# A graph network kernel: key gathers in a loop of six tiles with copied indices, instead of written-out batches of twelve

## The diff under test

The batch is six tiles (`KB`) instead of twelve. The batches are no longer written out but stand in a loop whose count follows the edges: two batches ("sides") in each of `batches2` turns, and one batch is asked for ahead. The offsets for a batch are copied to `kidx` and the indirect DMAs take them from there. The two key buffers have a tile of their own outside the ring. The score goes over three temporaries per side, at addresses that the loop computes. The key table of layer 2 is one number wide instead of four. The wait for the ring ahead of the first gather is gone.

```diff
-KB = 4 * PAIRS_STEP
-KBATCHES = 2 * NPAIR // KB
+KB = 2 * PAIRS_STEP
-    keys = {l: nc.dram_tensor(f"keys{l}", [R * NP_, 4], F32).ap() for l in (1, 2)}
+    keys = {l: nc.dram_tensor(f"keys{l}", [R * NP_, HEADS[l]], F32).ap() for l in (1, 2)}
...
-                def ask_keys(n):
-
-                    for t in range(n * KB, (n + 1) * KB):
-                        nc.gpsimd.indirect_dma_start(kb[:, n % KSEMS, t % KB, 0:4], None, keys[l], bass.IndirectOffsetOnAxis(idxr[:, t:t + 1], 0)).then_inc(k_in[l][n % KSEMS], 16)
...
-                pool.wait_ge(g_in[l - 1], 2 * RING * groups + (RING + 1))
+                batches2 = (bnd[NT] + (2 * PAIRS_STEP - 1)) // (2 * PAIRS_STEP)
+
+                def ask_keys(side, batch, n):
+
+                    nc.gpsimd.tensor_copy(kidx[:, side, :], idxr[:, ds(batch * KB, KB)]).then_inc(k_ix, 1)
+                    pool.wait_ge(k_ix, n)
+                    pool.sem_inc(turn, 1)
+                    for s in range(KB):
+                        nc.gpsimd.indirect_dma_start(kb[:, side, s, 0:H], None, keys[l], bass.IndirectOffsetOnAxis(kidx[:, side, s:s + 1], 0)).then_inc(k_in[l][side], 16)
+
+                def score(side, g):
+
+                    batch = 2 * g + side
+                    pool.wait_ge(k_in[l][side], 16 * KB * g + 16 * KB)
+                    nc.gpsimd.tensor_tensor(atmp[:, side, 0:KB * H].rearrange("p (c h) -> p c h", h=H), qs[:, ds(batch * (KB * H), KB * H)].rearrange("p (c h) -> p c h", h=H), kb[:, side, :, 0:H], ALU.add).then_inc(k_used[l], 1)
+                    pool.wait_ge(k_used[l], batch + 1)
+                    pool.sem_inc(turn, 1)
+
+                    nc.gpsimd.tensor_scalar(btmp[:, side, 0:KB * H], atmp[:, side, 0:KB * H], 0.0, SLOPE, ALU.min, ALU.mult).then_inc(b_used[l], 1)
+                    nc.gpsimd.tensor_scalar(ctmp[:, side, 0:KB * H], atmp[:, side, 0:KB * H], 0.0, None, ALU.max).then_inc(b_used[l], 1)
+                    pool.wait_ge(b_used[l], 2 * batch + 2)
+                    nc.gpsimd.tensor_tensor(al[:, ds(batch * (KB * H), KB * H)], btmp[:, side, 0:KB * H], ctmp[:, side, 0:KB * H], ALU.add).then_inc(al_step[l], PAIRS_STEP)
...
-                ask_keys(0)
-                ask_keys(1)
+                ask_keys(0, 0, kix_count + 1)
                 pool.wait_ge(qs_ready, l)
-                for n in range(KBATCHES):
-                    score(n)
-                    if n + 2 < KBATCHES:
-                        ask_keys(n + 2)
+                with pool.Fori(0, batches2) as g:
+                    ask_keys(1, 2 * g + 1, kix_count + (2 * g + 2))
+                    score(0, g)
+                    ask_keys(0, 2 * g + 2, kix_count + (2 * g + 3))
+                    score(1, g)
...
-                dve.wait_ge(al_step[l], NPAIR)
+                dve.wait_ge(al_step[l], 6 * batches2)
```

More of the change, by code:

```diff
@@ L40 @@
 NPAIR = R * NT * PAIRS_STEP
-KB = 4 * PAIRS_STEP
-KBATCHES = 2 * NPAIR // KB
-KSEMS = 3
-assert KBATCHES * KB == 2 * NPAIR
+KB = 2 * PAIRS_STEP
 SPREAD = 6
@@ L167, in gnn_kernel @@
         idxs = sb("idxs", [P, 2 * RING], I32)
+        kidx = sb("kidx", [P, 2, 2 * PAIRS_STEP], I32)
         rmask = sb("rmask", [P, T, R], BF16)
@@ L184, in gnn_kernel @@
         mx = sb("mx", [P, NT, 4])
+        kb = sb("kb", [P, 2, 2 * PAIRS_STEP, 4])
         qs = etmp[:, 0:T * 4]
         me = qs
-        low = sb("low", [P, KB * 4])
+        atmp = sb("atmp", [P, 2, KB * 4])
+        btmp = sb("btmp", [P, 2, KB * 4])
+        ctmp = sb("ctmp", [P, 2, KB * 4])
         z = sb("z", [P, 4])
@@ L190, in gnn_kernel @@
         qe = ringf[:, 0:T * R * 4]
-        kb = ringf[:, T * R * 4:T * R * 4 + KSEMS * KB * 16].rearrange("p (a t c) -> p a t c", a=KSEMS, c=16)
         s_x = [sem(f"s_x{i}") for i in range(4)]
@@ L245, in gnn_kernel @@
         qs_ready = sem("qs_ready")
-        k_in = {l: [sem(f"k_in{l}_{i}") for i in range(KSEMS)] for l in (1, 2)}
-        k_sum = {l: sem(f"k_sum{l}") for l in (1, 2)}
-        k_low = {l: sem(f"k_low{l}") for l in (1, 2)}
+        k_in = {l: [sem(f"k_in{l}_{i}") for i in range(2)] for l in (1, 2)}
+        k_used = {l: sem(f"k_used{l}") for l in (1, 2)}
+        k_ix = sem("k_ix")
         al_step = {l: sem(f"al_step{l}") for l in (1, 2)}
         nm_step = {l: sem(f"nm_step{l}") for l in (1, 2)}
+        b_used = {l: sem(f"b_used{l}") for l in (1, 2)}
         m_chain = {l: sem(f"m_chain{l}") for l in (1, 2)}
@@ L345, in _ @@
                         sp.dma_start(keys[l][r * NP_:(r + 1) * NP_, :].rearrange("(t p) h -> p t h", p=P),
-                                     kst[:, r, :, :]).then_inc(s_keys, 16)
+                                     kst[:, r, :, 0:HEADS[l]]).then_inc(s_keys, 16)
                 for r in range(R):
@@ L401, in _ @@
             nc.gpsimd.tensor_tensor(dinv[:, :], deg[:, :], half[:, :], ALU.pow).then_inc(dinv_ready, 1)
-            groups = (bnd[NT] + (RING - 1)) // RING
             rest = (bnd[NT] + (RING - 1 - RING * FIXED)) // RING
@@ L429, in _ @@
             nc.gpsimd.tensor_tensor(rstd[:, :], vare[:, :], half[:, :], ALU.pow).then_inc(rstd_ready, 1)
+            kix_count = 0
             for l in (1, 2):
                 H = HEADS[l]
-                def ask_keys(n):
-                    for t in range(n * KB, (n + 1) * KB):
-                        nc.gpsimd.indirect_dma_start(kb[:, n % KSEMS, t % KB, 0:4], None, keys[l], bass.IndirectOffsetOnAxis(idxr[:, t:t + 1], 0)).then_inc(k_in[l][n % KSEMS], 16)
[L438 to L447, removed]
@@ L449, in _ @@
-                pool.wait_ge(g_in[l - 1], 2 * RING * groups + (RING + 1))
-                pool.sem_inc(turn, 1)
-                pool.wait_ge(s_keys, 16 * R * l)
-                ask_keys(0)
-                ask_keys(1)
-                pool.wait_ge(qs_ready, l)
-                for n in range(KBATCHES):
-                    score(n)
-                    if n + 2 < KBATCHES:
-                        ask_keys(n + 2)
+                batches2 = (bnd[NT] + (2 * PAIRS_STEP - 1)) // (2 * PAIRS_STEP)
@@ new lines, in _ @@
+                pool.wait_ge(s_keys, 16 * R * l)
+                ask_keys(0, 0, kix_count + 1)
+                pool.wait_ge(qs_ready, l)
+                with pool.Fori(0, batches2) as g:
[3 more added lines that the diff above has]
+                    score(1, g)
+                pool.wait_ge(k_in[l][0], 16 * KB * batches2 + 16 * KB)
+                pool.sem_inc(turn, 1)
@@ L459, in _ @@
+                kix_count = kix_count + (2 * batches2 + 1)
                 for side in range(2):
```

## The program it belongs to

```python
xr = einsum('nd,rdf->rnf', x, W)              # 3 relations, three projections of all nodes
oi, oj = xr[etype, dst], xr[etype, src]       # per edge
qi, kj = oi @ q, oj @ k                       # per edge and head: a query and a key number
alpha = leaky_relu(qi + kj, 0.2)              # the score of the edge
m = segment_max(alpha, dst)
e = exp(alpha - m[dst])
z = segment_sum(e, dst)
out = segment_sum((e / z[dst])[:, :, None] * oj, dst) + b
```

## The kernel as it stood

| | before |
|---|---|
| median of 3 executions | 1988.29 us |
| lowest, highest | 1986.4, 2007.78 us |
| profiled execution, its span | 1995.59 us, 1993.7 us |
| TensorE busy | 1615.3 us (81%) |
| GpSimd busy | 1052.7 us (53%) |
| VectorE busy | 1002.6 us (50%) |
| key gathers (L436) | 360, 380.8 us busy, mean 1058 ns |
| mean granted TensorE clock | 0.862 |

### Profiler output for the unedited kernel

The page is one execution under the profiler, slowest core; times in us unless marked ns, Lnnn a source line. Parts: engine busy times, 40 slices in busy tenths (PEclk is TensorE's granted clock), DMA queues, the critical chain, the costliest instruction groups (busy, mean ns, idle before and its releaser), DMA issues.

```text
span 1993.7 us, 27502 instructions
## 1 busy us (share of the span) xinstructions
PE 1615.3 (81%) x6616; PEld 950.6 (48%) x6620; DVE 1002.6 (50%) x2491; ACT 180.3 (9%) x355; POOL 1052.7 (53%) x1190
## 2 busy tenths in 40 slices
PE   5897969999938997898998787567364899889997
PEld 4764635455426554565544443344131456445453
DVE  8589643444404888886778655033121334222232
ACT  1110111111100110010001112100000101000000
POOL 2573456655443788871777443337767100266664
PEclk9567989999956997898999898658565889899999
DMA  5322178877500131112888655201011211388888
GB/s 201 116 74 80 40 291 263 252 246 217 170 3 17 49 104 26 25 42 83 269 262 254 204 178 177 46 9 26 9 25 17 88 40 48 123 259 268 265 259 264
DMA packets 86646, 268.63 MB, mean 135 GB/s; under 512 B 31867, under 2 KB 32242, under 8 KB 86582
## 3 DMA queue, kind: packets, MB, share of 16 engines
q0 software_dynamic: 51840, 199.49, 33.3%
q1 hardware_dynamic: 34742, 68.32, 9.5%
HBM read 236.18 MB, written 31.57 MB: 134 GB/s over the span
## 4 chain that ended last, share of the span: by engine, by line
PE 67%; issue 15%; DVE 7%; POOL 6%; DMA 3%; ACT 1%; DVEq 1%; SPq 0%; POOLq 0%; another core or an unknown queue 0%; PEldq 0%; ACTq 0%
PE ps L1097 19%; PE ps L1068 10%; PE ps L1137 10%; PE ps L1139 6%; PE ps L1140 6%; POOL ring L436 4%; PE ps L1013 3%; PE ps L983 2%; PE ps L1010 2%; DVE stage L653 2%; PE ps L933 1%; PE ps L1026 1%; PE ps L946 1%; DMA wreg<-in_L_gnn_W 1%; PE ps L921 1%
## 5 line engine op out<-in xcount | busy, mean ns | idle before, releaser
L1097 PE MATMUL ps<-wreg,hT 128*128 128x384 f32 x1440 | 520.8, 516 | 107.0 <-issue 99.9
L409 POOL DMA_INDIRECT ring<-rows,idxr x304 | 305.1, 1003 | 386.6 <-PEq L1125 211.7
L436 POOL DMA_INDIRECT ring<-keys,idxr x360 | 380.8, 1058 | 168.3 <-issue 110.8
L1097 PEld LDWEIGHTS ps<-wreg,hT 128*128 128x128 f32 x1440 | 287.5, 201 | 329.1 <-issue 161.1
L1137 PE MATMUL ps<-ring,zw 128*128 x664 | 238.8, 516 | 34.3 <-DVE zw L898 26.0
L1068 PE MATMUL ps<-ring,zw 128*128 x664 | 238.8, 502 | 26.1 <-DVE zw L731 19.1
L828 DVE TENSOR_TENSOR hn<-hn,al 128x1024 f32 (+1 forms) x166 | 137.2, 827 | 140.3 <-issue 95.1
L409 POOL DMA_INDIRECT ring<-rows,idx x152 | 146.3, 962 | 108.5 <-PE ps L1068 67.0
L1137 PEld LDWEIGHTS ps<-ring,zw 128*128 128x128 f32 x664 | 129.2, 200 | 141.7 <-issue 77.5
L896 DVE TENSOR_TENSOR ring<-ring,al x166 | 159.4, 960 | 40.3 <-issue 22.3
L1068 PEld LDWEIGHTS ps<-ring,zw 128*128 128x128 f32 x664 | 115.1, 191 | 104.7 <-issue 58.3
(11 more groups left out here) (172 smaller groups left out, 1422.6 us busy)
## 6 DMA issues: line engine op xcount, KB each, us to landing
wreg<-in_L_gnn_W SPq DMA_DIRECT2D x12, 2304.0 KB, 8.8
rows<-stage SPq DMA_DIRECT2D x30, 386.0 KB
rows<-stage SPq DMA_DIRECT2D x30, 384.5 KB
ring<-keys,idxr POOLq DMA_INDIRECT x360
ring<-rows,idxr POOLq DMA_INDIRECT x304
rows<-wreg SPq DMA_DIRECT2D x10, 384.0 KB, 3.1
xs<-in_x SPq DMA_DIRECT2D x3, 1152.0 KB, 10.1
out_x<-xs SPq DMA_DIRECT2D x9, 384.0 KB
```

The lines of the kernel that those rows point to most:

```text
L409: nc.gpsimd.indirect_dma_start(ring[:, t % (2 * RING), 0:WIDTH[l]], None, rows[l], bass.IndirectOffsetOnAxis(idx[:, t:t + 1], 0)).then_inc ...
L436: nc.gpsimd.indirect_dma_start(kb[:, n % KSEMS, t % KB, 0:4], None, keys[l], bass.IndirectOffsetOnAxis(idxr[:, t:t + 1], 0)).then_inc(k_in ...
L1097: last = mm(ps[:, 2 * (nt % 2) + h, 0:HALF], hT[:, k, nt * P:(nt + 1) * P], wreg[:, r % 2, k, h * HALF:(h + 1) * HALF], start=(k == 0), st ...
```

## Expected

It took GpSimd to pace layer 1's maxima and TensorE to be short of issue in layer 2; plus 25 us in layer 1 and minus 5 us in layer 2 gave plus 20 us: 2010 us, range 1970 to 2045.

## Timing with the edit

Change in run time: -5.7%.

The kernel after takes 1879.61 us (median of 10 executions, 1873.28 to 1899.54) against 1996.77 us of the kernel before (10 executions beside them). The ratio is 0.9429, with a 95% interval of 0.9377 to 0.9481: the change makes the kernel 5.7% faster. The profiled execution took 1879.8 us, its span is 1878.0 us.

A forecast was written before the change was run, and what follows sets the result against it.

The forecast's parts named there:

- the one for layer 2: Layer 2: TensorE is short of issue, gathers starve it as before, the earlier start is mostly lost: about minus 5 us.
- the strongest way to the other side: Copies and loop cost almost nothing, pauses between six gathers free TensorE in layer 2: about 1955 us; no separate chance given.
- Six tiles of keys and scores: Layer 1 on GpSimd: 8.75 us gathers, 2 us score, 1 us copy and loop; 11.8 us per six tiles against 10.0.
- Eighteen gathers fewer: Query spreading: early gathers held TensorE about 1.2 us each; 18 fewer beside it give back about 22 us in each layer.
- the scores were to end some 45 us later: Layer 1: scores end some 45 us later, TensorE's projection tail hides about 20 us, so plus 25 us.
- copies and loop cost time: GpSimd: a copy with its wait and loop registers for every six tiles, estimated at 1 us.

## Afterwards

### Why the prediction was wrong

The prediction was 2010 us, slower by 1.1%; the kernel became 5.7% faster. The main cause: in layer 2 GpSimd's key gathers, issued in runs of twelve with only 1.63 us of break in 16.41 us, kept TensorE and VectorE from issuing (18 matmuls in 40 us, against 126 after the change), and batches of six, with a break of 2.20 to 2.39 us after each, end that. Layer 2's stage (from the reading of its spread queries to the first matmul on gathered rows) fell from 405.4 us to 296.5 us. With nothing but a second break of 1.26 us put into the middle of each batch of twelve, that stage took 271.3 us and the kernel 1854.93 us, a ratio of 0.9411 to the kernel before; with the runs of twelve left whole and only the keys or the buffer changed it took 420.6 and 415.6 us. It is the break and not the length of the run: twelve gathers in a row followed by a break of 2.87 us, with the score cut in halves, gave 291.0 us.

The step that failed is the one for layer 2: "the gathers starve it as long as before, the added pauses let it run", about minus 5 us with the earlier start. It read the window rightly (18 matmuls in 40 us, short of issue and not of scores) but charged the shortage to each gather, so that about the same number of gathers would cost about the same. In this stage it is no price per gather. With the same 180 gathers in layer 2, in unchanged batches, the added break alone took 134 us off the stage (405.4 to 271.3 us). In place of minus 5 us, layer 2 gave 126.6 us: 108.9 us in its stage and 17.7 us in the stretch ahead of it. The prediction named pauses that free TensorE as the strongest way to the other side, but priced them at nothing beyond the 22 us of each layer: 1955 us, where even these 44 us off the 1988.29 us of the kernel before would have been 1944 us.

The other terms held:

- Six tiles of keys and scores were to take 11.8 us in layer 1; they took 11.6 us.
- As a price per gather the cost was right only in the query spreading. Eighteen gathers fewer beside the query spreading were to give back about 22 us in each layer: it was 22.8 us in layer 1; in layer 2 the stretch that holds the spreading became 17.7 us shorter. The break of 1.26 us inside each batch, with as many gathers as before, left layer 1's stretch as it was (61.2 us against 61.0 us).
- In layer 1 the scores were to end some 45 us later and TensorE's projection tail to hide about 20 us of it, plus 25 us in all. The gathers ended 44.4 us later, counted from the first one; the first matmul on gathered rows came 18.8 us later (41.6 us less the 22.8 us), so 25.6 us were hidden.
- That copies and loop cost time fits too. With batches of six written out, and no loop, the kernel took 1828.25 us (ratio 0.9178, against 0.9429 with the change): layer 1's stretch from the reading of its spread queries to its first matmul on gathered rows and layer 2's stage took 330.3 and 272.0 us there, 363.5 and 296.5 us with the change. The gain comes from the size of the batches; what came with the loop (copies, temporaries, one batch ahead instead of two) gives part of it back, and which of these does was not tested.

Rivals that fell: key rows of 4 bytes in layer 2 alone left the kernel at a ratio of 0.9895 [0.9778, 1.0011], and taking them out of the changed kernel lost nothing (0.9378 [0.9308, 0.9449]). A key buffer of its own outside the ring left 1985.69 us.

Open is by which path a run of gathers holds back the instructions of other engines. That the time of moving the data is not it is shown by the narrow keys (1.7% of the DMA engines' time instead of 7.5%, and still 23 matmuls in 40 us). Nor does the trace show TensorE waiting for instructions from DRAM: when it took up 64 matmuls at 1472.8 us, no packet of instructions is recorded since 1394 us, and the next started at 1474.0 us. That it is the making of the descriptors (the entries that tell a DMA engine what to move) on GpSimd is not shown; gathers issued by another engine weren't tried. Open too is whether the share of breaks or the number of gathers per microsecond decides, as both moved together in every run.

### What to carry to other kernels

Where a chain of waits has many short pieces of "issue" on engines that wait for nothing, and another engine issues indirect DMAs back to back, look at the breaks between these DMAs before counting them: here five useless operations per twelve gathers were worth 5.9%. Spread other work of the issuing engine (scores, copies) between its gathers instead of collecting it after a long run. A short break is no cure everywhere: the same one gave nothing in layer 1's query spreading, where only fewer gathers helped. And try the one constant alone before a rewrite: a batch of six instead of twelve, written out, gave 8.2%, the rewrite with it 5.7%.

### What the runs showed of the hardware

A run of gathers does not hold TensorE back at once. In layer 1's query spreading of the kernel before the crawl (a matmul or a few at a time, with idle time that ends in "issue" between them) began 3.3 us after the first gather (560.4 to 563.7 us); in layer 2's 8.0 us after it (1274.4 to 1282.4 us), where the matmuls came more slowly. That is about 50 and 41 recorded matmuls, with about as many recorded weight loads beside them. The Trainium skill, on the page "TensorE: Matmul & The Clock Gate" (section "Architectural detail: the array is 16× 32×32, not 1× 128×128"), gives TensorE an engine queue of 64 instructions, which is of the same order; no run here measures its depth. A fixed stock does not explain the rest: in layer 2's stage 128 matmuls ran in 41.9 us of gathers (1335.1 to 1377.0 us) before the crawl set in.

Nor does the crawl end with the last gather. In the kernel before it went on for 4.3 us (590.1 to 594.4 us), 5.0 us (1304.1 to 1309.1 us) and 5.0 us (1467.9 to 1472.8 us). That fits what the break of 1.26 us did: where the crawl had not begun, in layer 2's stage, it kept the crawl away; where it had, in layer 1's query spreading, it did not end it.

In layer 1's stage the runs of twelve did no such harm: from 700 to 740 us of the kernel before TensorE ran at clock 1.00 with 131 matmuls. Three things differ there from layer 2, and no run tells them apart. VectorE was busy with operations of 128x1024 elements with two inputs. A gather took 1.22 us instead of 0.94 us, so that 0.60 gathers came in a microsecond instead of 0.73. And the score of four heads made the break longer: 2.50 us in 20.0 us (706.90 to 709.40 us), 12.5%, which lies between the tenth that crawled and the sixth that did not. The Trainium skill's page "SBUF — State Buffer" (section "Who interferes with whom") says that VectorE instructions with two SBUF inputs contend with GpSimd ones that read SBUF; the longer gathers, which take their offsets from SBUF, agree.
